# Patches of a vision tower put in table order: level 2 by a 0/1 product, level 1 straight from its gathers, and the padding written by SyncE

### What does this kernel compute?

```python
def _level(x, idx, W, b, p, gp):                  # p = 1, 2, 4; gp = 16
    t = x.reshape(Bsz, C, h, p, h, p).transpose(0, 2, 4, 3, 5, 1).reshape(Bsz, h * h, p * p * C)
    t = t[:, idx]
    t = t.reshape(Bsz, h * h // gp, gp * p * p * C)
    return t @ W.T + b
outs = [_level(x, idx, W, b, p, GP) for idx, W, b, p in Ws]
outs = [outs[0]] + [_interp_linear(o, n_tokens) for o in outs[1:]]
y = jnp.concatenate(outs, axis=-1)
h = y @ Wf.T + bf
h = h + attention(layernorm(h))
h = h + experts(layernorm(h))
```

### What was edited?

- Level 2 is gathered no more. `x2in` is loaded whole in grid order, the table is broadcast to all partitions, and VectorE compares it with the partition's number into a 0/1 matrix `onehot`; TensorE multiplies it with `x2in` in 8 products (384 columns each), which puts the rows in table order. ScalarE copies them to `g2t`, and TensorE transposes that image by image.
- Level 1 is gathered through an index laid out so that `g1r` needs one copy on VectorE (`g1t`); the trips of both levels through DRAM (`g1_d`, `g2_d`) are gone.
- SyncE issues 15/16 of each padding store, behind its constant loads and ahead of the store of `o2s`; GpSimd issues the last 16th where it issued the whole. Those that used the whole now also wait for `st_pad`.
- SyncE's constant loads wait for no gather.
- TensorE runs 22 products more whose result nobody reads (`keep(22)`), behind level 1.
- The places where GpSimd waits between level 0's gathers, and for what, are changed.

```diff
         @block.sync
-            sp.dma_start(i2[:, :], idx2.rearrange("(p c) -> p c", p=P)).then_inc(s["ld_idx2"], 16)
-            sp.dma_start(i1[:, :], idx1.rearrange("(p c) -> p c", p=P)).then_inc(s["ld_idx1"], 16)
+            for c in range(NX1):
+                sp.dma_start(i1[c * T1:(c + 1) * T1, :], idx1.rearrange("(t h g) -> h t g", h=NX1, g=G1)[c]) \
+                    .then_inc(s["ld_idx1"], 16)
+            sp.dma_start(i2b[:, :], idx2.partition_broadcast(P)).then_inc(s["ld_idx2"], 16)
             sp.dma_start(i0[:, :, :], ...)
+            sp.dma_start(x2in[:, :, :], x2.rearrange("(h p) n -> p h n", p=P)).then_inc(s["ld_x2"], 16)
...
-            sp.wait_ge(s["ga2"], 16 * (T2 * GP // P))
-            for c in range(T2 * GP // P):
-                sp.dma_start(by_image[c], g2[:, c, :]...).then_inc(s["st_g2"], 16)
             for dst, src in behind_rows:
                 sp.dma_start(dst, src).then_inc(s["ld_const"], 16)
-            sp.wait_ge(s["st_g2"], 16 * (T2 * GP // P))
-            for k in range(B // B2):
-                sp.dma_start(x2r[:, k, :], rows[k]).then_inc(s["ld_x2"], 16)
-            sp.wait_ge(s["ga1"], 16 * (T1 * GP // P))
-            sp.dma_start(g1_d..., g1r[:, :, :]).then_inc(s["st_g1"], 16)
-            sp.wait_ge(s["st_g1"], 16)
-            sp.dma_start(g1[:, :, :], g1_d...).then_inc(s["ld_g1"], 16)
+            sp.wait_ge(s["dve_init"], 5)
+            padding(sp, padt, ..., 0, NE - 1).then_inc(s["st_pad"], 16)
+            padding(sp, padt2, ..., 0, NE - 1).then_inc(s["st_pad"], 16)
             sp.wait_ge(s["dve_o2"], 1)
...
         @block.tensor
+            pe.wait_ge(s["dve_oh"], 2)
+            pe.wait_ge(s["ld_x2"], 16)
+            for c in range(K2):
+                for n in range(2):
+                    for h in range(K2):
+                        last = nc.tensor.matmul(BK[:, 2 + 2 * c + n, 0:N2], onehot[:, h, c::K2],
+                                                x2in[:, h, n * N2:(n + 1) * N2], start=(h == 0), stop=(h == K2 - 1))
+            last.then_inc(s["pe_g2"], 1)
             pe.wait_ge(s["ld_fold"], n_fold)
...
                 pe.wait_ge(s["act_o1"], B // 4)
+                keep(22)
                 pe.wait_ge(s["dve_wf"], 2)
                 pe.wait_ge(s["ld_o2"], 32)
...
         @block.vector
+            for h in range(K2):
+                last = nc.vector.tensor_scalar(onehot[:, h, :], i2b[:, :], pid[:, 0:1], float(h * P), ALU.subtract, ALU.is_equal)
+            last.then_inc(s["dve_oh"], 1)
...
+            dve.wait_ge(s["ga1"], 16 * G1)
+            nc.vector.tensor_copy(g1t[:, :, :].rearrange("p b (g c) -> p g b c", c=C1),
+                                  g1r[:, :, :].rearrange("p g (b c) -> p g b c", c=C1)).then_inc(s["dve_g1"], 1)
             lanes()
...
         @block.gpsimd
-            pool.wait_ge(s["ld_idx2"], 16)
-            for c in range(T2 * GP // P):
-                nc.gpsimd.indirect_dma_start(g2[:, c, :], None, x2, ...).then_inc(s["ga2"], 16)
-            pool.wait_ge(s["ld_idx1"], 16)
+            pool.wait_ge(s["ld_idx1"], 32)
...
-                    if at == 9:
-                        pool.wait_ge(s["act_wf"], 2)
+                    if at == 10:
+                        pool.wait_ge(s["act_x2T_"], 1)
+                    if at == 13:
                         pool.wait_ge(s["dve_wf"], 1)
-                    if at == 12:
-                        pool.wait_ge(s["act_x2T_"], 1)
                     if at == 17:
-                        pool.wait_ge(s["dve_g1"], 1)
-                    if at == 20:
-                        pool.wait_ge(s["act_x1T_"], 1)
-                    if at == 24:
+                        pool.wait_ge(s["act_x1T_"], 2)
+                    if at == 22:
                         pool.wait_ge(s["dve_o2"], 1)
-                    if at == 29:
-                        pool.wait_ge(s["ld_o2"], 32)
+                    if at == 27:
+                        pool.wait_ge(s["act_o1"], 4)
...
-            nc.gpsimd.dma_start(slot_d[0:NE * SEG, :]..., padt[:, :, :]...).then_inc(s["st_id0"], 16)
-            nc.gpsimd.dma_start(slot_d[NE * SEG:NE * SEG + P * PR, :]..., padt2[:, :, :]...).then_inc(s["st_id1"], 16)
+            padding(nc.gpsimd, padt, ..., NE - 1, NE).then_inc(s["st_id0"], 16)
+            padding(nc.gpsimd, padt2, ..., NE - 1, NE).then_inc(s["st_id1"], 16)
```

More of the change, by code:

```diff
@@ L46, in vit_tower @@
     RUNS = {0: ((0, 0, P), (1, 0, E - P), (1, E - P, P)), 1: ((2, 0, P),)}
-    NX1, NX2 = X1 // KH, X2 // P
+    NX1, NX2 = X1 // KH, X2 // KH
     G1, B2 = GP // NX1, P // T2
+    assert T2 * NX2 == P and T1 * NX1 == P and NX2 * (T2 * GP // P) == GP and G1 == T1 * GP // P
     assert X0 + T2 + T1 == P
@@ L71, in vit_tower @@
     slot_d = nc.dram_tensor("slot_rows", (NE * SEG + P * PR, RW), fp32).ap()
-    g1_d = nc.dram_tensor("level1_patches", (idx1.shape[0], x1.shape[1]), fp32).ap()
-    g2_d = nc.dram_tensor("level2_patches", (B, idx2.shape[0], C2), fp32).ap()
     o2_d = nc.dram_tensor("level2_rows", (B * T2, E), fp32).ap()
@@ L109, in vit_tower @@
         w1s = sb("w1s", [KH, NX1, EM])
-        w2s = sb("w2s", [P, NX2, EM])
+        w2s = sb("w2s", [P, X2 // P, EM])
         wf = sb("wf", [EM, 3, E])
@@ L131, in vit_tower @@
         i1 = sb("i1", [P, T1 * GP // P], i32)
-        i2 = sb("i2", [P, T2 * GP // P], i32)
         n_shared, n_pixels = 17800, 5840
@@ L161, in vit_tower @@
         early_pixels = carve(pixels, n_pixels)
-        g2 = early_pixels([P, T2 * GP // P, B * C2])
+        K2 = x2.shape[0] // P
+        assert K2 == T2 * GP // P
+        x2in = early_pixels([P, K2, B * C2])
         g1r = early_pixels([P, T1 * GP // P, B * C1])
         g0 = early_pixels([P, TT, GP, B * C0])
-        g1 = carve(pixels, n_pixels)([T1, GP, B * C1])
         hrow = carve(pixels, n_pixels)([P, B, E])
@@ L179, in vit_tower @@
         qs, ks = [early([KM, HEADS, T], bf16)], [early([KM, HEADS, T], bf16)]
-        x2r = early([P, B // B2, X2])
-        x2Ts = early([P, B // B2, NX2, P])
+        x2Ts = early([KH, B * T2, NX2])
+        early([P, 2 * B // B2 * X2 - B * T2 * NX2])
         o2s = early([P, B // B2, E])
@@ L208, in vit_tower @@
         under_qs([P, N_QK1 + N_X2])
-        g1t = under_qs([P, B // 2, X1])
-        under_qs([P, B // 2, X1])
+        g2t = under_qs([P, B, KH])
+        x1Ts = under_qs([KH, B // 2, NX1, P])
+        g1t = under_qs([P, B, KH])
         padt2 = under_qs([P, PR, RW])
-        x1Ts = under_qs([KH, B // 2, NX1, P])
-        w2f = sb("w2f", [P, NX2, E])
+        i2b = under_qs([P, T2 * GP], i32)
+        onehot = under_qs([P, K2, T2 * GP])
+        w2f = sb("w2f", [KH, NX2, E])
         oT = sb("oT", [P, G, T])
@@ L319, in hidden @@
             return H[(t - NEARLY + 1) % 2]
-        names = ("ld_const ld_fold ld_idx0 ld_idx1 ld_idx2 ga0 ga1 ga2 dve_init pool_init act_xs "
+        names = ("ld_const ld_fold ld_idx0 ld_idx1 ld_idx2 ga0 ga1 dve_init pool_init act_xs "
                  "pe_xT pe_h pe_x1T pe_q pe_k pe_v pe_s pe_nmT pe_st pe_pv "
@@ L325, in vit_tower @@
                  "act_yb dve_st2 dve_mv2 dve_yn dve_st3 dve_mv3 dve_x2 dve_lg dve_pick dve_ls dve_cnt dve_pr dve_adr act_ex pe_rk act_xc dve_ln pool_vid st_id0 st_id1 pool_rs1 pool_rs2 pool_rs3 "
-                 "pe_wT act_wT pe_wf act_wf dve_wf dve_g1 dve_b pe_x2T_ act_x2T_ pe_o2 dve_o2 st_o2 ld_x2 ld_o2 pe_x1T_ act_x1T_ pe_o1 act_o1 st_g2 st_g1 ld_g1 st_qA0 st_qA1 st_qB0 st_qB1 ld_qk0 ld_qk1 ld_mx0 ld_mx1 pool_var1 pool_var2 pool_var3 pool_ln pool_h2 pool_r "
+                 "pe_wT act_wT pe_wf act_wf dve_wf act_g2 dve_g1 dve_b pe_x2T_ act_x2T_ pe_o2 dve_o2 st_o2 ld_x2 dve_oh pe_g2 ld_o2 pe_x1T_ act_x1T_ pe_o1 act_o1 st_qA0 st_qA1 st_qB0 st_qB1 ld_qk0 ld_qk1 ld_mx0 ld_mx1 pool_var1 pool_var2 pool_var3 pool_ln pool_h2 pool_r "
                  "r_dve r_diagd pe_row pe_tot r_tab r_early "
@@ L329, in vit_tower @@
                  "m_sc0 m_sc1 m_sc2 m_sc3 ld_p0 ld_p1 ld_p2 ld_p3 ld_p4 ld_p5 ld_p6 ld_p7 c_first c_out "
-                 "out_done dve_lane st_bias m_b0 m_b1 m_b2 r_hot").split()
+                 "st_pad out_done dve_lane st_bias m_b0 m_b1 m_b2 r_hot").split()
         s = {n: sem(n) for n in names}
@@ L369, in half, with padding @@
             return (i - p) // 2
+        def padding(eng, rows, to, low, high):
+            n = P // NE
+            return eng.dma_start(to[low:high], rows[low * n:high * n, :, :].rearrange("p r c -> p (r c)"))
         def wait_prev(eng, which, count):
@@ L386, in rows @@
                         sp.wait_ge(s[f"st_id{p}"], 16 * TOPK * TT * ((SEEN + 1 - p) // 2) + 16)
+                    sp.wait_ge(s["st_pad"], 32)
                 wait_prev(sp, s["m_xT"], t - NB + 1)
@@ L858, in step @@
                     a_mx(i, p, 1)
-            by_image = g2_d.rearrange("b (p c) n -> c p b n", p=P)
-            rows = g2_d.rearrange("(k b) (t g) n -> k (b t) (g n)", b=B2, g=GP)
-            sp.wait_ge(s["ga2"], 16 * (T2 * GP // P))
```

(128 more changed lines are left out.)

3 lines of the change are left out of this document (removed).

### Where does the old version spend its time?

One profiled execution on the slowest core, in us unless ns is written; L12 is line 12 of the kernel. 1 busy time (PEld: TensorE's weight loads), 2 busy tenths in 40 slices (PEclk: granted clock), 3 DMA queues, 4 the chain that ended last, 5 costly groups with the idle time before them and its releaser, 6 DMA issues.

```text
span 750.3 us, 22571 instructions
## 1 busy us (share of the span) xinstructions
PE 686.9 (92%) x7799; PEld 597.5 (80%) x7799; DVE 454.0 (61%) x1321; ACT 368.6 (49%) x882; POOL 388.2 (52%) x599
## 2 busy tenths in 40 slices
PE   3486799999999999999888999999999999998995
PEld 2375666777777777777667989999999999998995
DVE  6401466788888888888876764444444444443448
ACT  1132256667776776666673433343434353433452
POOL 7773123567777777777675553333333434343322
PEclk9997999999999999999999999999999999999999
DMA  8876644444444444444329633848428433579569
GB/s 188 189 114 197 147 104 107 95 108 109 113 117 111 108 113 103 111 108 119 98 76 273 186 109 102 236 139 226 120 79 234 140 97 84 156 211 252 163 217 343
DMA packets 96842, 110.76 MB, mean 148 GB/s; under 512 B 18465, under 2 KB 85106, under 8 KB 96434
## 3 DMA queue, kind: packets, MB, share of 16 engines
q1 hardware_dynamic: 79250, 79.64, 40.6%
q0 software_dynamic: 11792, 27.18, 12.0%
q10 hardware_dynamic: 5712, 2.79, 2.3%
HBM read 142.22 MB, written 33.96 MB: 235 GB/s over the span
## 4 chain that ended last, share of the span: by engine, by line
issue 33%; PE 29%; POOL 14%; DVE 10%; DMA 5%; POOLq 4%; SPq 3%; ACT 2%; DVEq 0%; ACTq 0%
POOL pixels L774 5%; PE BK L986 5%; PE BK L1038 5%; PE BK L1027 4%; PE BK L1006 4%; PE BK L892 3%; POOL pixels L1929 3%; POOLq L773 3%; POOL pair_rows L764 2%; PE BK L1066 2%; PE BK L994 2%; POOL slot_rows L1996 2%; DVE negmax L1643 1%; PE BK L1083 1%; PE BK L968 1%
## 5 line engine op out<-in xcount | busy, mean ns | idle before, releaser
L544 ACT ACTIVATE pixels<-BK,shared 128x128 f32<-128x128 f32 x474 | 131.2, 375 | 188.8 <-PE BK L501 150.6
L764 POOL DMA_INDIRECT pair_rows<-pixels x79 | 78.7, 996 | 193.7 <-DVE pixels L727 167.9
L501 PE MATMUL BK<-pixels,shared 64*128 64x128 f32 x2844 | 174.8, 273 | 2.4 <-DMA shared<-ew 1.4
L501 PEld LDWEIGHTS BK<-pixels,shared 64*128 64x128 f32 x2844 | 170.5, 188 | 4.5 <-issue 4.2
L520 PE MATMUL BK<-shared,pixels 64*128 64x192 f32 x1752 | 160.9, 328 | 3.2 <-issue 1.9
L520 PEld LDWEIGHTS BK<-shared,pixels 64*128 64x128 f32 x1752 | 143.2, 187 | 4.9 <-issue 4.8
L1643 DVE TENSOR_REDUCE negmax<-BK 128x6 f32<-128x1536 f32 x64 | 112.4, 1756 | 23.4 <-PE BK L1006 22.1
L1384 ACT ACTIVATE shared<-BK 128x1536 f32<-128x1536 f32 x64 | 92.7, 1449 | 7.8 <-PE BK L1027 7.0
L1996 POOL DMA_INDIRECT slot_rows<-xr,adr x64 | 64.8, 1013 | 37.6 <-issue 14.7
L726 DVE TENSOR_TENSOR pixels<-BK,shared 128x192 f32<-128x192 f32 x73 | 26.1, 357 | 63.5 <-PE BK L520 63.2
L713 DVE TENSOR_TENSOR pixels<-pixels 128x1 int32<-128x1 f32 x60 | 9.6, 159 | 84.2 <-PE BK L487 82.8
(11 more groups left out here) (245 smaller groups left out, 1093.6 us busy)
## 6 DMA issues: line engine op xcount, KB each, us to landing
shared<-ew SPq DMA_DIRECT2D x150, 288.0 KB
shared<-ew SPq DMA_DIRECT2D x75, 576.0 KB
shared<-qk_parts SPq DMA_DIRECT2D x112, 96.0 KB, 3.2
shared<-expert_biases SPq DMA_DIRECT2D x75, 99.0 KB
pixels<-slot_rows POOLq DMA_DIRECT2D x64, 104.0 KB
qk_parts<-shared SPq DMA_DIRECT2D x32, 192.0 KB, 2.0
shared<-qk_parts SPq DMA_DIRECT2D x16, 288.0 KB, 3.7
shared<-pair_rows SPq DMA_DIRECT2D x12, 384.0 KB, 8.2
```

The lines of the kernel that those rows point to most:

```text
L501: last = nc.tensor.matmul(hidden(t)[h * HC + c], w1h[w][rows, (k + h) % NK, c * P:(c + 1) * P], xtT[p][rows, k, :], start=(c == 0 and k == ...
L544: last = nc.scalar.activation(hT[p][:, c * P:(c + 1) * P], hidden(t)[c], ACT.Gelu, bias=bias[w][:, c:c + 1])
L764: nc.gpsimd.indirect_dma_start(pair_d, bass.IndirectOffsetOnAxis(t_dst[:, t:t + 1], 0), ysum[t % NB][:, :], None).then_inc(s[f"m_sc{t % NB ...
```

### What were the times without the change?

| what | value |
| --- | --- |
| median of 3 runs | 753.03 us |
| the profiled execution, its own time | 752.36 us |
| its span in the profile | 750.3 us |
| PE busy (TensorE) | 686.9 us, 92% of the span |
| POOL busy (GpSimd) | 388.2 us, 52% |
| DVE busy (VectorE) | 454.0 us, 61% |
| ACT busy (ScalarE) | 368.6 us, 49% |

### Faster or slower?

New time over old: 1.0072, so slower.

The kernel after takes 757.17 us (median of 12 runs, 754.97 to 763.23), the kernel before 751.98 us (12 runs, 749.58 to 755.74) on the same chips: ratio 1.0072, 95% interval 1.0048 to 1.0095. The change makes it 5 us slower, where 5.5 us less were forecast. The profiled execution took 757.11 us, its span is 755.2 us.

The account below looks back on a forecast made before the run. Until the image steps GpSimd issuing gathers was taken to bound the kernel, then a chain on TensorE. Gains of 4.0 + 1.0 + 0.5 = 5.5 us gave 753.0 to 747.5 us, 8 times in 10 between 743.5 and 752.5.

Parts of the forecast that it names:

- Level 0's last gather lands near 56 us: 4.0 us earlier: GpSimd's gathers: two removed (2.5 us), a 1.9 us wait gone, one more index load (about 0.4 us): 4.0 us gained.
- the wait of 1.9 us: Level 0 gathers: a gather's wait on `w0f`, to be removed if the new waits come as late as they look.
- The way to the other side: Before the image steps: SyncE's padding and expert biases delay gathers and level 2 rows; steps start 4 us later, 757 us.
- About 1 us back from the padding gone ahead: First image's parts through DRAM: 15/16 of GpSimd's padding stores gone ahead, less DMA traffic, about 1 us gained.
- 0.5 us from the clock: Around the start of the image steps: 22 idle products raise the granted clock (0.69 and 0.79), some 0.5 us gained.
- After that everything is a chain on TensorE, so the gain should reach the end: From the image steps on: TensorE's chain alone counts, so the whole 5.5 us should reach the kernel's end.

Follow-up runs that it names:

- the first set: One set of runs comparing four follow-up kernels (buffer put back; before moved by 32 or 64 bytes; DRAM tensors redeclared) with the kernel before, there 751.39 us (17 runs).

### Why was the prediction wrong?

5.5 us less were forecast (753.0 to 747.5 us), and the kernel came out 5.2 us slower than before (757.17 against 751.98 us).

**The main cause, which the prediction did not have: the place of one buffer.** The change deletes an index buffer of 32 bytes a partition ahead of the large buffer `shared` into which the expert weights are loaded, and that buffer no longer starts on a multiple of 256 bytes. With the 32 bytes put back as an unused buffer, the kernel after goes from 757.17 to 754.06 us (from 1.0072 to 1.0021 of before). The kernel before, with this buffer and all behind it moved by 32 bytes and no instruction changed, takes 756.76 us (1.0058 of before, 1.0032 to 1.0083); moved by 64 bytes 1.0069; by 256 bytes 0.9989 (0.9965 to 1.0013), no loss; with the large buffer alone moved by 64 bytes 1.0040 (1.0012 to 1.0068). The mean packet of 1,536 bytes takes 97.3 ns before, 107.0 after, 105.8 with the move by 32 and 98.0 with that by 256. Declaring the deleted DRAM tensors again, so that those behind them stand where they stood, brought nothing back (1.0087).

That the address costs this time is shown. That the time is lost in the stage of the expert tiles, where TensorE waits for the longer packets, is likely but less sure. TensorE's waits ahead of the two products of a tile add up to 3.4 to 6.2 us in the four profiles with the buffer on a multiple of 256, and to 6.4 to 8.3 in the five with it off one. The stage itself takes 371.7 (before), 371.7, 372.0 and 374.6 us in the first four and 378.6 (after), 375.9, 376.0, 377.6 and 372.8 in the others: 3.7 us apart in the mean, but with one pair the wrong way round. The 6.9 us between the profiles of before and after are more than the 3.8 that the medians give the buffer's place; up to 1.7 of them can be a stretch of half clock.

The Trainium skill, "DMA: Bandwidth & Descriptors", section "How a descriptor splits into AXI transactions", bears on this: by the vendor's account a descriptor that starts on a multiple of 256 bytes is cut into transactions of 256, and one that doesn't makes its first transaction start at the boundary below, with the bytes ahead of its own fetched and not used. Here 256 bytes were free and 32 and 64 dear (128 was not run), though it is the writing side, the buffer on the chip, that was moved. By that rule a packet of 1,536 bytes would take 7 transactions instead of 6, an estimate of 17% more from the page; measured are 5 to 11% in the mean of the five profiles off a multiple. And the quickest quarter of these packets takes 65 ns or less on or off it, which a surcharge on every packet would not leave. So the effect of the address is shown, and the mechanism stays open.

**The step that failed in the prediction's own sum: "Level 0's last gather lands near 56 us: 4.0 us earlier", so that the steps over the images start that much earlier.** The counting of GpSimd's time was right: it started the last gather at 53.70 us instead of 57.66, 4.0 us earlier (two gathers less, the wait of 1.9 us gone, the first gather 0.8 us later because two index loads stand ahead of it, and some gathers less slow). But the gather landed at 58.66 us instead of 60.0, and the level 2 rows, on which TensorE's queue waits, came back at 58 us. So the first image's transpose starts only 0.55 us earlier. This is the mis-sized term: 0.55 us for 4.0. The prediction took the time from a gather's issue to its landing as fixed (2.3 us before), and it was 5.0.

**The way to the other side that the prediction named, SyncE's padding holding up gathers and level 2 rows, did happen**, and should have had a price in the sum: 3.1 MB of padding were issued near 27 us, and the DMA share in the 10 us ahead of the steps went from 0.27 to 0.92. With the padding back on GpSimd, and the buffer in place, the level 2 rows took 3.0 us instead of 10.4, the first scores came 3.0 us ahead of before, and the kernel took 0.9973 of before (0.9947 to 0.9999) instead of 1.0021 (0.9995 to 1.0047). The forecast of 757 us for this way met the measured time by luck: the steps did not start 4 us later than before, as it said, but 0.55 us earlier. The delay ate the gain of the gathers and, with the buffer in place, left the kernel within 0.3% of before; the rest is the buffer's place.

**"About 1 us back from the padding gone ahead, 0.5 us from the clock."** The first was read from the wrong stretch. The DMA share from 60 to 70 us fell from 0.96 to 0.01, but the load of the first image's parts runs from 80 us on, where the share was 0.47 before and 0.51 after; it took 4.34 us instead of 4.62. The clock rose as forecast, 1.00 instead of 0.79 from 60 to 70 us, and from the first transpose to the first store of the parts 12.1 us passed instead of 12.8. That the idle products did this is not shown, as no run leaves them out. From the transpose to the first row maximum the two terms gave 0.9 us for 1.5.

**"After that everything is a chain on TensorE, so the gain should reach the end."** What gain there was reached the last image: 1.4 us at the first row maximum, 2.0 at the last. It did not reach the end: in the tile stage TensorE also waits for transfers, with DMA shares above 1 in some windows before as well (1.08 from 470 to 480 us).

The sum as the runs have it, in ratios to before: 0.9973 for the change with both repairs, the buffer in place and the padding on GpSimd (2.0 us faster, where 5.5 were forecast), 1.0021 with the padding on SyncE (3.6 us more), 1.0072 with the buffer off its place as well (3.8 us more). Each step has an uncertainty of some 2 to 3 us, and what the padding costs was measured only with the buffer in place.

### What carries over to other kernels?

Deleting or adding a small buffer moves every buffer behind it. Where the kernel has a stage that waits for DMA, compare the start addresses of the buffers that it loads into, and put them back (here a multiple of 256 bytes was enough) with an unused buffer if need be, before judging a change by its time. If a stage that was not edited gets slower, compare its packets' durations by size. And traffic moved off one busy stretch has to be priced where it lands: a small transfer that others wait for, behind megabytes in the same stretch, took 9 to 10 us instead of 3.

### What did the runs show of the hardware?

- The effect of the start address on DMA packets into the chip's on-chip memory: median 74 to 78 ns for 1,536 bytes in all four profiles with the buffer on a multiple of 256, 96 to 106 ns in all five with it off one. The quickest quarter of these packets takes 65 ns or less in all nine, so it is not a fixed surcharge on every packet. For 768 bytes the means hardly part (41.5 to 42.6 ns against 42.2 to 44.2), and those of 792 bytes do not follow the address (52.0 to 56.3 against 52.3 to 56.9).
- Issuing the store of the expert biases (1,536 KB) held ScalarE's sequencer for 4.65 us before, 11.57 us after, with the padding under way, and 1.26 us with the padding on GpSimd. A transfer's issue is not a fixed cost (the DMA share from 30 to 40 us was 0.95, 0.93 and 0.38 in the three): in the kernel after, the copies of level 1 stood behind it and started at 44.33 us.
- TensorE's granted clock fell to half (1.2 GHz) for 3 to 14 us near the first images' start (84 to 101 us) in six of the nine profiles, worst in the kernel after with the 32 bytes put back, and not in those of before, of after and of before with the buffer moved by 256 bytes. It goes with neither address nor change. Single executions of one kernel spread by up to 8 us, and those with a low mean clock tend to be the slow ones: among those of the kernel before in the first set, 758.29 us at a share of 0.977 and 750.27 at 0.990.
